# Graph attention on one core: single-row fetches for one slot in three of four chunks instead of one of two, from lists of byte offsets

**Trace summary.** How to read it: one execution, slowest core, us unless ns; L and a number is a source line. 1 busy time by engine, 2 the same in 40 slices (tenths; PEclk the granted TensorE clock), 3 DMA queues, 4 the chain that set the end, 5 groups by cost and what they waited for, 6 DMA issues and landing times.

```text
span 4269.3 us, 43889 instructions
## 1 busy us (share of the span) xinstructions
PE 782.6 (18%) x3576; PEld 764.7 (18%) x3576; DVE 2329.2 (55%) x3116; ACT 1297.7 (30%) x927; POOL 3196.0 (75%) x3373
## 2 busy tenths in 40 slices
PE   4201212121111112121212121212121211111110
PEld 4101212121111112121212121212121211111110
DVE  7115656565655555555555565656565656565553
ACT  3202323232323232333333232323232323232320
POOL 6777777777777777777777777777777777777757
PEclk8555555555555555555555555555555555555555
DMA  6404444444444444444444444444444444444444
GB/s 191 148 18 133 143 144 138 149 134 153 131 157 131 156 131 154 133 156 131 156 131 152 135 148 139 146 141 145 142 140 147 138 149 133 154 131 157 131 142 143
DMA packets 247396, 600.82 MB, mean 141 GB/s; under 512 B 134400, under 2 KB 155136, under 8 KB 230384
## 3 DMA queue, kind: packets, MB, share of 16 engines
q1 hardware_dynamic: 130096, 368.74, 24.2%
q0 software_dynamic: 109120, 226.94, 20.6%
q10 hardware_dynamic: 7808, 2.08, 0.3%
HBM read 359.88 MB, written 237.57 MB: 140 GB/s over the span
## 4 chain that ended last, share of the span: by engine, by line
POOL 50%; issue 23%; DMA 11%; ACTq 8%; DVE 4%; SPq 3%; ACT 1%; PE 1%; POOLq 0%; DVEq 0%
POOL rows L436 45%; DMA src_c<-in_src 7%; ACTq L632 5%; DMA rows<-table,src_c 3%; ACTq L628 2%; POOL seeds L439 2%; POOL dump L436 2%; SPq L371 1%; SPq L395 1%; DMA dump<-running,last_idx 1%; POOL sums L436 0%; DVE top L837 0%; PE banks L531 0%; ACT dump L654 0%; DVE att L889 0%
## 5 line engine op out<-in xcount | busy, mean ns | idle before, releaser
L436 POOL DMA_INDIRECT rows<-table,src_c x3063 | 2900.6, 947 | 939.4 <-issue 914.3
L567 PE MATMUL banks<-wscore,feat_c 128*128 128x8 f32 x3250 | 714.4, 362 | 3237.1 <-DVE banks L919 3215.3
L567 PEld LDWEIGHTS banks<-wscore,feat_c 128*128 128x128 f32 x3250 | 702.6, 331 | 3249.1 <-DVE banks L919 3056.8
L837 DVE TENSOR_TENSOR_SCAN sums<-fade_w,banks 128x3432 f32<-128x3432 f32 (+1 forms) x126 | 913.4, 7249 | 4.3
L637 ACT ACTIVATE expd<-expo 128x100 f32<-128x100 f32 (+1 forms) x126 | 36.0, 286 | 2507.0 <-DVE expo L904 2507.0
L653 ACT ACTIVATE dump<-sums 128x3300 f32<-128x3300 f32 (+1 forms) x126 | 773.5, 6139 | 0.3 <-DVE sums L837 0.3
L919 DVE TENSOR_TENSOR banks<-rows,banks 128x3300 f32<-128x3300 f32 (+1 forms) x126 | 751.5, 5964 | 0.0
L889 DVE TENSOR_TENSOR att<-att,rows 128x100 f32<-128x100 f32 (+1 forms) x126 | 42.8, 339 | 779.3 <-DMA rows<-table,src_c 779.2
L888 DVE TENSOR_TENSOR att<-att,own 128x4 f32<-128x4 f32 x62 | 10.9, 175 | 736.6 <-DMA rows<-table,src_c 736.6
L645 ACT ACTIVATE fade_w<-fade 128x3432 f32<-128x3432 f32 (+1 forms) x126 | 383.4, 3043 | 80.9 <-DVE fade L913 80.9
L436 POOL DMA_INDIRECT dump<-running,last_idx x98 | 99.4, 1014 | 31.7 <-issue 28.4
(11 more groups left out here) (143 smaller groups left out, 766.4 us busy)
## 6 DMA issues: line engine op xcount, KB each, us to landing
running<-dump SPq DMA_DIRECT2D x124, 1700.0 KB
feat_c<-in_feats SPq DMA_DIRECT2D x125, 832.0 KB
own<-table SPq DMA_DIRECT2D x4032, 0.5 KB
own<-table ACTq DMA_DIRECT2D x3904, 0.5 KB
rows<-table,src_c POOLq DMA_INDIRECT x3063, 2.5
rows<-in_x SPq DMA_DIRECT2D x21, 448.0 KB, 4.0
table<-tab SPq DMA_DIRECT2D x14, 462.0 KB, 4.7
out<-fade_w SPq DMA_DIRECT2D x14, 448.0 KB, 4.7
```

The lines of the kernel that those rows point to most:

```text
L436: return pool.indirect_dma_start(to, None, rows_of, bass.IndirectOffsetOnAxis(ap=idx, axis=0))
L567: last = pe.matmul(banks[:, 7, SCORES + i * 2 * H:SCORES + (i + 1) * 2 * H], feat_c[:, b, i, :], wscore[:, :, :].rearrange("p a h -> p (a ...
L837: return dve.tensor_tensor_scan(dst_ap, factors, plus, 0.0, ALU.mult, combine)
```

**Old kernel.**

| | before |
|---|---|
| time, median of 3 runs | 4264.81 us |
| the profiled execution's own time / its span | 4271.05 us / 4269.3 us |
| GpSimd busy | 3196.0 us (75%) |
| VectorE busy | 2329.2 us (55%) |
| ScalarE busy | 1297.7 us (30%) |
| DMA moved | 600.82 MB, mean 141 GB/s |
| chain that ended last, by engine | POOL 50%, issue 23%, DMA 11%, ACTq 8%, DVE 4%, SPq 3% |

**Task.**

```python
h = relu(layernorm(x))
hn = (h @ W_node.T).reshape(N, 4, 32);  e = (edge_attr @ W_edge.T).reshape(E, 4, 32)
att = sum(concat([hn[src], hn[dst], e], -1) * a, -1);  att = where(att > 0, att, 0.2 * att)
m = maximum(segment_max(att, dst), 0);  ex = exp(att - m[dst])
denom = segment_sum(ex, dst) + (E - deg)[:, None] * exp(-m)
out = x + segment_sum((ex / denom[dst])[:, :, None] * hn[src], dst).reshape(N, 128)
```

**Change tried.** In each round of four chunks, chunks 1, 2 and 3 have their last slot fetched row by row (chunk 2 of the run, and the last chunk, are left out). The three lists of a round, 384 rows, are issued over four steps, 48 rows a step by SP (partitions 0 to 63) and 48 by ACT (64 to 127), read into registers in two batches of 24. Before the chunks start, src is loaded whole, DVE picks the 93 slots, PE turns them, DVE scales them to byte offsets, and SP stores them to `own_ids` in HBM, from which each queue loads its 192 offsets of the next round. A row is addressed by its byte offset in a byte view of the table. SP fetches 256 rows ahead of its first chunk instead of 128.

```diff
-    OWN = T // 2
+    ROUNDS = T // ROUND_OF                      # ROUND_OF = 4
+    OWN = ROUNDS * OWN_A_ROUND                  # OWN_A_ROUND = 3, HALF = 64, A_STEP = 48
+    ROW_BYTES = 4 * W
+    table_bytes = table.bitcast(mybir.dt.uint8).rearrange("n b -> (n b)")
+    own_ids = nc.dram_tensor("own_ids", (OWN, P), I32).ap()
-        own_i = sb("own_i", [1, 2, P], I32)
-        own = sb("own", [P, 2, W])
+        own_sp = sb("own_sp", [1, 2 * P], I32)
+        own_act = sb("own_act", [1, OWN_A_ROUND * HALF], I32)
+        own = sb("own", [P, OWN_A_ROUND, W])
+        def own_of(t, r):
+            if isinstance(t, int) and (t == 2 or t >= T - 1):
+                return None
+            return r - 1 if r else None
# SP
+            sp.dma_start(src_all, src).then_inc(src_all_in, 16)
...
-            def fetch(part, at, size, b):
-                _, picked = nc.values_load_multi_w_load_instructions(
-                    own_i[0:1, b, at:at + size], engines=(mybir.EngineType.SP,), min_val=0, max_val=N - 1,
-                for i in range(size):
-                    sp.dma_start(own[at + i:at + i + 1, b, :], table[bass.ds(picked[i], 1), :]).then_inc(own_in[part][b], 16)
+            def fetch(start, j, run):
+                sp.dma_start(own_bytes[run:run + 1, j, :], table_bytes[None, bass.ds(start, ROW_BYTES)]).then_inc(own_in[j][run // HALF], 16)
+            def load_own(q):
+                sp.dma_start(own_sp[0:1, 0:OWN_A_ROUND * HALF].rearrange("p (j i) -> p j i", i=HALF),
+                             own_ids[None, bass.ds(q * OWN_A_ROUND, OWN_A_ROUND), 0:HALF]).then_inc(own_sp_in, 16)
...
             def load_and_fetch(t, b, before, r, turn):
                 load_chunk(t, b, before, r, turn)
-                fetch_part(b, r // 2)
+                for at in (r * A_STEP, r * A_STEP + A_STEP // 2):
+                    starts = pick(at, A_STEP // 2)
+                    if at + A_STEP // 2 == OWN_A_ROUND * HALF and not (isinstance(t, int) and t == T - 2):
+                        load_own(turn + 1)
+                    for start, (j, run) in zip(starts, places(at, A_STEP // 2)):
+                        fetch(start, j, run)
# GpSimd
-                for c in range(CUT if last else CHUNK - b):
+                for c in range(CUT if last else CHUNK if own_of(t, r) is None else CHUNK - 1):
# PE
+            pe.transpose(banks[0:OWN, 5, 0:P], own_f[:, :, :].rearrange("p q j -> p (q j)"), ident[:, :]).then_inc(own_turned, 1)
# ACT: pick, fetch and load_own as on SP, for partitions 64 to 127
-                    fetch_part(2 + b, 1 - r // 2)
+                step, q = (r - 1) % ROUND_OF, turn + 1 if r else turn
+                for at in (step * A_STEP, step * A_STEP + A_STEP // 2):
...
-            fourwise(act, STEPS, weights, empty_and_fetch, after=4)
+            fourwise(act, STEPS, weights, empty_and_fetch, after=6)
# DVE
+            def list_own():
+                dve.wait_ge(src_all_in, 16)
+                dve.tensor_copy(own_f[:, :, :], src_all[...][:, :, 2 * CHUNK - 1::CHUNK]).then_inc(own_picked, 1)
+                dve.wait_ge(own_turned, 1)
+                dve.tensor_scalar(own_t[:, :], banks[0:OWN, 5, 0:P], float(ROW_BYTES), None, ALU.mult).then_inc(own_scaled, 1)
```

More of the change, by code:

```diff
@@ L29 @@
 CUT = 16
-BY_SP = 32
-BY_ACT = 32
+ROUND_OF = 4
+OWN_A_ROUND = 3
+HALF = 64
+A_STEP = OWN_A_ROUND * HALF // ROUND_OF
 AT_ONCE = 32
@@ L61, in gnn_kernel @@
     NG, NO = KT // GROUP, KT // OUT_GROUP
-    OWN = T // 2
-    PARTS = ((0, BY_SP), (BY_SP, 2 * BY_SP), (2 * BY_SP, 2 * BY_SP + BY_ACT), (2 * BY_SP + BY_ACT, P))
-    assert 2 * (BY_SP + BY_ACT) == P
+    ROUNDS = T // ROUND_OF
+    OWN = ROUNDS * OWN_A_ROUND
+    ROW_BYTES = 4 * W
+    assert T % ROUND_OF == 1 and 2 * HALF == P and OWN <= P
     assert E == QP * QT * PIECE and RUN == T * CHUNK and T % 2 == 1 and N == KT * P and KT % (2 * GROUP) == 0
@@ L164, in gnn_kernel @@
         rows = sb("rows", [P, 2, CHUNK, W])
-        own_i = sb("own_i", [1, 2, P], I32)
-        own = sb("own", [P, 2, W])
+        own_sp = sb("own_sp", [1, 2 * P], I32)
+        own_act = sb("own_act", [1, OWN_A_ROUND * HALF], I32)
+        own_f = sb("own_f", [P, ROUNDS, OWN_A_ROUND])
+        own_t = sb("own_t", [OWN, P], I32)
+        own = sb("own", [P, OWN_A_ROUND, W])
         keep = sb("keep", [P, H, SLOTS])
@@ L185, in gnn_kernel @@
         zeros = blank[:, :]
+        src_all = feat_c[:, :, :, :].rearrange("p b i e -> p (b i e)").bitcast(I32)[:, 0:RUN]
+        own_bytes = own[:, :, :].bitcast(mybir.dt.uint8)
         x_all = [rows[:, :, :, :].rearrange("p b c w -> p (b c w)")[:, 0:KT * D // 2],
@@ L247, in gnn_kernel @@
         dump_ready, dumped = sem("dump_ready"), pair("dumped")
-        own_ids_in, own_in, sp_past, act_past = sem("own_ids_in"), [pair(f"own_in{part}_") for part in range(len(PARTS))], sem("sp_past"), sem("act_past")
+        src_all_in, own_picked, own_turned, own_scaled, own_out, own_sp_in, own_act_in = (
+            sem("src_all_in"), sem("own_picked"), sem("own_turned"), sem("own_scaled"), sem("own_out"), sem("own_sp_in"), sem("own_act_in"))
+        own_in, sp_past, act_past = [pair(f"own_in{j}_") for j in range(OWN_A_ROUND)], sem("sp_past"), sem("act_past")
         gmax_diag, gmax_spread, tail_max, tail_scale, tail_scaled, tail_sums, tail_row_in, merged_ready, merged_out = (
@@ L300, in slots_of, with gathered, places @@
             return 0, CHUNK
+        def own_of(t, r):
+            if isinstance(t, int) and (t == 2 or t >= T - 1):
+                return None
+            return r - 1 if r else None
+        def gathered(t, r, turn):
+            even = 2 * CHUNK - 1
+            if r % 2:
+                return (CHUNK - 1) * (2 * turn + (r + 1) // 2)
+            if r == 2:
+                return even * turn + 2 * CHUNK
+            return even * turn + CHUNK + (0 if isinstance(t, int) and t == 0 else 1)
+        def places(at, size):
+            return [((at + i) // HALF, (at + i) % HALF) for i in range(size)]
         def flat(ap):
@@ L331, in load_ids @@
                 sp.dma_start(dst_c[:, b, :], dst_runs[:, bass.ds(t * CHUNK, SLOTS)]).then_inc(dstc_in[b], 16)
-            def load_own_ids(o, b):
-                with nc.allow_non_contiguous_dma("one index of each run"):
-                    sp.dma_start(own_i[:, b, :], src[:, bass.ds(o * (2 * CHUNK) + 2 * CHUNK - 1, 1)].rearrange("p o -> o p")).then_inc(own_ids_in, 16)
             def load_feats(t, b):
@@ L341, in _ @@
                 sp.dma_start(x_all[g % 2][:, g // 2 * GROUP * D:(g // 2 + 1) * GROUP * D], x_v[:, g * GROUP * D:(g + 1) * GROUP * D]).then_inc(x_in[g], 16)
+            sp.dma_start(src_all, src).then_inc(src_all_in, 16)
             for b in range(2):
                 load_ids(b, b)
-                load_own_ids(b, b)
             for g in range(NG):
@@ L358, in _ @@
                 zero_seeds(j)
+            sp.wait_ge(own_scaled, 1)
+            sp.dma_start(own_ids[:, :], own_t[:, :]).then_inc(own_out, 16)
             for b in range(2):
@@ L364, in _, with pick @@
             sp.dma_start(first_edge_v, fe_i[:, :]).then_inc(first_out, 16)
-            def fetch(part, at, size, b):
-                _, picked = nc.values_load_multi_w_load_instructions(
-                    own_i[0:1, b, at:at + size], engines=(mybir.EngineType.SP,), min_val=0, max_val=N - 1,
+            def pick(at, size):
+                _, starts = nc.values_load_multi_w_load_instructions(
+                    own_sp[0:1, at:at + size], engines=(mybir.EngineType.SP,), min_val=0, max_val=ROW_BYTES * (N - 1),
                     skip_runtime_bounds_check_because="src holds node numbers, as for the gathers")
-                for i in range(size):
-                    sp.dma_start(own[at + i:at + i + 1, b, :], table[bass.ds(picked[i], 1), :]).then_inc(own_in[part][b], 16)
[L373 to L376, removed]
+                return starts
+            def fetch(start, j, run):
[3 more added lines that the diff above has]
+                             own_ids[None, bass.ds(q * OWN_A_ROUND, OWN_A_ROUND), 0:HALF]).then_inc(own_sp_in, 16)
+            sp.wait_ge(own_out, 16)
+            sp.dma_start(own_sp[0:1, :].rearrange("p (j i) -> p j i", i=P), own_ids[None, 0:OWN_A_ROUND:2, :]).then_inc(own_sp_in, 16)
             for i in range(TABS):
                 sp.wait_ge(table_out[i], 16 * len(range(i, NG, TABS)))
-            sp.wait_ge(own_ids_in, 32)
+            sp.wait_ge(own_sp_in, 16)
             sp.sem_inc(sp_past, 1)
-            for part in range(len(PARTS)):
-                fetch_part(part, 0)
+            for at in range(0, 2 * P, AT_ONCE):
+                for i, start in enumerate(pick(at, AT_ONCE)):
+                    fetch(start, (at + i) // P * 2, (at + i) % P)
+            load_own(1)
             sp.wait_ge(run_seed_in, 16)
@@ L406, in load_and_fetch @@
                 load_chunk(t, b, before, r, turn)
-                if isinstance(t, int) and not 2 <= t < 2 * OWN:
```

(64 more changed lines are left out.)

**Forecast.** GpSimd's back-to-back gathers were taken to bound the kernel: 4264.8 us, less 37.6 for 30 gathers dropped, plus 1 for preparing the lists, gives 4228 us, range 4222 to 4260.

**Outcome.** New time over old: 0.9916, so faster.

| | before | after |
|---|---|---|
| time, median (range) | 4264.24 us (4263.21 to 4266.23) | 4228.59 us (4226.96 to 4231.08) |
| ratio, 95% interval | | 0.9916 (0.9899 to 0.9934) |
| the profiled execution's own time / its span | 4271.05 / 4269.3 us | 4229.0 / 4226.6 us |
| DMA moved | 600.82 MB | 602.25 MB |

What follows compares the result with a forecast made beforehand.

Steps and rivals of the forecast that it cites:

- What bounds the kernel: GpSimd's row gathers run back to back and set the time: 3063 of them at 1.254 us each.
- The sum: Whole kernel: 4264.8 us before, less 37.6 for gathers, plus 1 for added preparation, gives 4228 us.
- The term of the gathers: GpSimd's row gathers: 30 fewer at 1.254 us each, 37.6 us less.
- The 1 us for making the lists: Ahead of the first gather: src load of 1.6 MB, copy, transpose and store, given 1 us together.
- The issue price: Single-row fetches on SP and ACT: byte offsets cut a row from 0.417 us to about 0.3 us.
- The second batch of register reads: SP and ACT, each step: two batches of register reads instead of one, perhaps 1.3 us more.
- Everything fits: SP and ACT steps: at about 0.3 us a row, 48 rows fit each step's idle time.
- the prediction's reckoning of this step: SP's loop-jump step: 5.4 us idle against 8 us added at the old row price, 3 us over.
- the dearer price: SP at 0.417 us a row: 8 us added, 3 over in the jump step, made good by the next.
- The way to the other side: SP or ACT overruns without cheaper issue, GpSimd waits for ids: 2 us a round more, 4287 us; slower 0.12.
- the rival: Late ids from SP or ACT stall GpSimd over 30 rounds, 4287 us; chance of slower 0.12.

**Why the prediction was right.**

The cause of the 35.7 us is the number of gathers, 30 fewer at 1.25 us. GpSimd ran them end to end before and after, so a gather less is its spacing less of time. Two runs show it from either side: with the new fetches and lists kept but the 30 gathers put back, the kernel took 4264.6 us, as before the change (4264.4 us); with the 30 gathers taken out of the old kernel and nothing fetched in their place, it took 4225.9 us, 38.4 us less.

- **What bounds the kernel.** The prediction read GpSimd's idle time, 939.4 us of which all but 25 us waited for nothing, as a fixed cost of each gather. That was right: the busy share of 75% looks like room, but the 0.30 us ahead of each gather comes with it. The Trainium skill, page "Perfetto Trace Analysis", section "DMA Optimizations", says that balancing DMAs over the engines that can issue them may help when descriptor generation is the limit; here each gather that left GpSimd was worth 1.25 us, while no run shows that descriptor generation is what fills a gather's time.
- **The sum**, 4264.8 - 37.6 + 1 = 4228 us: measured 4228.6 us. The term of the gathers is shown: 36.1 us when they were put back and 38.4 us when they alone were taken out. The 1 us for making the lists is not: the first gather started 0.9 us later (141.8 to 142.7 us), but between 140.9 and 143.3 us over all profiled kernels that make the lists. That the sum came out to 0.6 us is partly luck, since the runs of one kernel lie 3 to 4 us apart.
- **The issue price.** The prediction expected the 37 ns multiplication of a row number ahead of each single-row fetch to go, perhaps the 29 ns move too, and a row to cost about 0.3 us. The multiplication went, the move stayed, and a row costs 0.322 us instead of 0.417. The second batch of register reads was put at 1.3 us a step; two reads of 24 take 2 x 1.686 us where one of 32 took 2.151 us, 1.2 us more.
- **"Everything fits"** was not quite so. In the step where SP's loop jumps back the last row is issued at 2078.18 us, when ScalarE's `dump` had been ready since 2076.46 us (its last copy there starts at 2076.05 us and takes 0.41 us): 1.7 us late. Two things in the prediction's reckoning of this step were off: of the 5.4 us that it read as idle 0.6 us was the load of the next list (4.65 us were left), and it kept the length of the step, while from one `dump` to the next it was 31.1 us before (2062.91 to 2093.98) and 27.8 us after (2048.64 to 2076.46). In a step as long as before, the 48 rows would have fitted with some 1.5 us to spare; why it got shorter no run shows. The next step made it good, as the prediction had said for the dearer price.
- **The way to the other side** had a right mechanism and a wrong condition. It said that without a cheaper issue SP's lateness would hold up GpSimd, 4287 us. With row numbers in the lists, and so with the multiplication back, a row cost 0.09 us more, SP was late in plain steps too, and the time stayed at 4229.2 us. A late step isn't a lost one; what counts is whether the issue of a round of four chunks fits into the 121.4 us that its 97 gathers take. With the old price it fitted by 1 us, so the rival was nearer than the time shows. Sixteen more rows a step on SP broke it: SP's round took 125.1 us, GpSimd waited up to 4.9 us at a time for its ids, 105.8 us more in all than in the kernel after, and the time was 4330.2 us.

So the byte offsets bought room and no time: 17 us of SP's idle time a round, with 1 us a round left when they were undone (28.1 us of waiting for `dump` in some 29 rounds, 513.8 us with them).

**What to carry to other kernels.**

When one engine runs the same instruction end to end, its price is the spacing of starts, not the busy time, and work moved off it is worth count times spacing for as long as the engines that take it over keep up. Compare what they add with their idle time over a whole round of the loop, not step by step: a step that is late by some microseconds costs nothing where the next ones have room. Take that idle time from the steady rounds alone: with row numbers put back SP waited 116.9 us for `dump` over the span, of which 88.8 us lay before 500 us and after 4000 us. A queue's share of the chain that ended last is not a price either: there it was 21% for SP, against 7% with byte offsets, at the same time. Price a small issue from a group that holds nothing else; a group of 48 with a register read in it read as 0.359 us a row where it was 0.322.

**What the runs showed of the hardware.**

- Going from a row number to a byte offset dropped one register operation of 37 ns from each row and saved 95 ns of the spacing on SP; with row numbers put back it cost 0.09 us a row again. The operation and the form of the address were not changed apart. The DMA instruction itself was 225 ns with a row of 132 floats, and 225 or 228 ns with 528 single bytes.
- A register read of 24 values took 1.686 us and one of 32 took 2.151 us, 58 ns for a further value. The Trainium skill, page "Runtime: NRT & Kernel Launch", section "Instruction fetch mechanics", gives about 200 ns a register even for bulk reads; these reads took 70 ns a value at 24, and the measurement decides.
- Where SP's loop jumps back, 6.2 us pass between the end of the store and the next issue (2049.53 to 2055.72), and 7.3 us in the next round (2171.00 to 2178.27), against 0.2 us in plain steps; it was 6.15 us before the change (2063.45 to 2069.60), when the loop issued 32 rows a step instead of 48. That the jump is the reason was not tried by itself. The Trainium skill, page "Runtime: NRT & Kernel Launch", section "Instruction fetch mechanics", says that a taken branch out of the fetched window stalls until the target has been fetched; no run shows whether that happens here.
